# Two small-headed attentions with scores of 32 rows in rings of four, a reordered close, and alignment transfers from two queues

## The chip, the cores and the metric

The kernel runs on all 8 cores of one Trainium2 chip, on two dies of four cores (0 to 3 and 4 to 7). Each pair of cores works on one of four sequences; towards the end each core of a pair keeps one half of the 256 positions. No core waits for another. The metric is the device time in microseconds of the slowest core. Before the change three runs gave 350.47, 349.05 and 349.45 us (median 349.45).

## What is computed

One chain of eight blocks acts on `x`, of shape (4, 256, 128), each added to `x` after a layer norm. `c` is a context of the same shape.

```python
x = x + attention_L0(norm(x), c)          # 16 heads of 64
x = x + experts_L0(norm(x))               # 8 experts
x = x + attention_L1(norm(x), c, mask)    # 16 heads of 8, rotary, ALiBi, mask
x = x + experts_L1(norm(x))               # 16 experts, 32 tokens each
x = x + align_L2(c, norm(x))              # pairwise distances, dynamic time warping, path
x = x + experts_L2(norm(x))
x = x + attention_L3(norm(x), c, mask)    # 16 heads of 8, additive mask
x = x + ternary_L3(norm(x))               # quantised linear layer
```

L1 and L3 are ordinary softmax attentions with a head size of 8: `softmax(Q K^T * 8**-0.5 + bias) V`, then an output projection with a bias. L1 adds `-slope(h) * |i - j|` and the mask, L3 only a mask. The alignment fills a table row by row, `R[i,j] = D[i,j] + min(R[i-1,j], R[i,j-1], R[i-1,j-1])`, from the Euclidean distances D.

## The kernel before

Every engine runs a program written out by hand in the order of the blocks; the order within an engine is fixed, and semaphores join them. The three attentions share four functions, one for each engine: `att_pe` (TensorE), `att_act` (ScalarE), `att_dve` (VectorE) and `att_pool` (GpSimd). They are called with "a0" (`wide`, heads of 64), "a1" (L1) and "a3" (L3, `one`: 128 query rows, two heads to a unit).

A unit u is a 128x512 tile of scores. a1 has 16 units (a head each, 256 queries as two halves n), a3 has 8. A loop over pairs p works as a pipeline. In a1 and a3 it goes like this:

- GpSimd (line 540) multiplies the queries `qT` by a column of `hmask` that is nonzero in the 8 rows of one head, once for each of the 16 heads, into six slots of `qz`.
- TensorE, step p: the scores of pair p (line 354: four fp32 matmuls of 128 rows, 128 of weights, 256 moving columns, each of two passes), into one of four banks `scores_at[u % 4]`; then the transposes of the exponentials of pair p-1 (line 365, eight), into `bT[g % 2]`; then the values times the transposed exponentials of pair p-2 (lines 396, 390).
- VectorE, for each unit: adds bias and scale and takes the maximum in one instruction for each half (line 479), into `logit[:, u % 2]`, once the exponential of unit u-2 is done; then it copies the odd transpose out of its bank (line 489). After half the pairs and after all of them it forms the reciprocals of the sums and spreads them (lines 496 to 505).
- ScalarE: two exponentials for each unit with their sums (line 440), into `probs[:, u % 2]`, once the transpose of unit u-2 is done; then it copies the even transpose (line 450).
- TensorE brings the spread reciprocals over the array (line 414), ScalarE copies them (line 454), and VectorE multiplies (line 511, semaphore `_norm`). This happens once for each half of the heads, z = 0 and 1.
- The output projection (line 785 for a1, 1541 for a3) and its bias row (lines 788, 1542) follow when all of `att_pe` is done. VectorE adds the result to `x` (line 255).

a0 has its own order: its score matmuls take 64 rows, alternately rows 0 to 63 and 64 to 127 of the array.

Ahead of a1 and of a3 stand 13 and 10 matmuls of the identity (`keep_warm`, line 296) that compute nothing.

The alignment: VectorE computes distances in two halves of columns (lines 1100 to 1102). SyncE writes each half to DRAM (`skew`, line 1125), and then reads it back skewed, in 16 column blocks called lanes (line 1130): lane k, rows 0 to 63 ("near"), then for all lanes rows 64 to 127 ("far"). Each is a DMA of 8 KB in 64-byte runs. VectorE then runs 158 steps (lines 1154, 1160, 1164); lane k joins at step 2k. It waits for the near lanes in five groups: lane 0 before step 0, lanes 1 and 2 before step 2, 3 to 5 before 6, 6 to 10 before 12, 11 to 15 before 22; and for all the far ones before step 64.

## Time and profile before

| | |
|---|---|
| median of 3 runs | 349.45 us |
| the profiled execution | 349.61 us |
| span of its slowest core (core 1) | 347.7 us |
| spans of all cores | 344.4 to 347.7 us |
| TensorE matmul busy | 241.4 us (69%) |
| VectorE busy | 210.9 us (61%) |
| ScalarE, GpSimd busy | 98.8 us (28%), 26.3 us (8%) |
| attention L1, first scores to the addition | about 115.5 to 148.6 us |
| alignment, first lane issued to the last step | about 184.4 to 257 us |
| attention L3, first scores to the addition | about 322.3 to 340.4 us |

Times are of one profiled execution, counted from the start of the span of the core. PE is TensorE's matmul, PEld its weight load, DVE is VectorE, ACT is ScalarE, POOL is GpSimd, SP is SyncE, and SPq is its issue of DMAs. A busy share is a mean over blocks that have different limits, so the argument goes by stretches. PEclk is the granted clock of TensorE as a share of 2.4 GHz.

### The profile page before, as it was taken

To read this page: it belongs to the slowest core of one execution; us is meant where nothing else is said; L and a number is where in the kernel's file an instruction comes from. 1 tells how busy PE (TensorE), PEld (TensorE's weight loads), DVE (VectorE), ACT (ScalarE), POOL (GpSimd) and SP (SyncE) were. 2 spreads that over 40 slices of the span, in tenths; PEclk is the share of its full clock that TensorE was granted. 3 is DMA by queue.
4 is the path that set the end of the run, shared out by engine and by line. 5 is a ranking of instruction groups with operands and counts; after the bars stand their busy time and mean duration, and the time that the engine had idled before them with its cause. 6 is when DMAs were issued, how large, how long until landed. Compare 5 with 4: busy or idle time off the path is not lost.

```text
span 347.7 us, 5387 instructions; the slowest of 8 cores (344.4 to 347.7 us)
## 1 busy us (share of the span) xinstructions
PE 241.4 (69%) x1737; PEld 196.3 (56%) x1737; DVE 210.9 (61%) x1117; ACT 98.8 (28%) x289; POOL 26.3 (8%) x65
## 2 busy tenths in 40 slices
PE   5999999999999999798990000000090459899982
PEld 4676768799999777496790000000080219799751
DVE  0446663454434566447244799999999889543554
ACT  0437770422222377631434000000000001231560
POOL 1000000100000640011012000000000000001500
PEclk9988999999999999999996555555576557999996
DMA  7999999200001950000002110000010000000000
GB/s 180 275 347 250 293 338 303 66 0 2 0 2 47 266 174 0 2 3 0 2 3 38 11 13 1 1 0 1 18 23 0 0 0 3 0 3 2 0 3 8
DMA packets 16575, 23.25 MB, mean 67 GB/s; under 512 B 7513, under 2 KB 10209, under 8 KB 16162
## 3 DMA queue, kind: packets, MB, share of 16 engines
q1 hardware_dynamic: 16546, 22.90, 23.0%
q8 instruction: 14, 0.23, 0.3%
q14 instruction: 15, 0.12, 0.1%
HBM read 22.22 MB, written 0.33 MB: 65 GB/s over the span
## 4 chain that ended last, share of the span: by engine, by line
PE 52%; DVE 29%; issue 7%; ACT 4%; DMA 3%; SPq 2%; POOL 2%; POOLq 0%; DVEq 0%; ACTq 0%
PE bank L296 9%; PE bank L666 7%; DVE arena L1164 7%; PE bank L354 6%; DVE best L1160 6%; DVE best L1154 4%; PE bank L365 4%; PE bank L652 4%; DVE arena L1335 3%; PE bank L561 3%; PE bank L1426 2%; PE bank L384 2%; ACT probs L440 2%; PE bank L1437 2%; SPq L1130 2%
## 5 line engine op out<-in xcount | busy, mean ns | idle before, releaser
L296 PE MATMUL bank<-ident 128*128 128x128 f32 x360 | 51.5, 300 | 70.9 <-DVE arena L1164 69.1
L296 PEld LDWEIGHTS bank<-ident 128*128 128x128 f32 x360 | 48.2, 213 | 72.3 <-issue 69.4
L1154 DVE TENSOR_TENSOR best<-arena 64x16 f32<-64x16 f32 x158 | 26.7, 169 | 11.5 <-DMA arena<-dist_at 6.0
L354 PE MATMUL bank<-work 128*128 128x256 f32 (+1 forms) x160 | 32.5, 401 | 0.1
L666 PE MATMUL bank<-xnT,arena 128*128 128x256 f32 x128 | 29.2, 381 | 0.6 <-DVE work L733 0.6
L1164 DVE TENSOR_TENSOR_SCAN arena<-best,arena 64x17 f32<-64x17 f32 x158 | 29.2, 185 | 0.1
L440 ACT ACTIVATE probs<-logit,nmx 128x256 f32<-128x256 f32 x48 | 24.0, 501 | 17.0 <-DVE nmx L479 17.0
L354 PEld LDWEIGHTS bank<-work 128*128 128x128 f32 (+1 forms) x160 | 23.4, 193 | 5.8 <-issue 2.4
L289 POOL TENSOR_TENSOR rstd<-ve,neghalf 128x2 f32<-128x2 f32 (+1 forms) x8 | 5.2, 646 | 282.0 <-DVE ve L280 282.0
L666 PEld LDWEIGHTS bank<-xnT,arena 128*128 128x128 f32 x128 | 23.7, 190 | 3.9 <-DVE work L733 1.0
L365 PE MATMUL bank<-ident,probs 128*128 128x128 f32 x160 | 23.0, 281 | 3.7 <-ACT probs L440 2.2
L365 PEld LDWEIGHTS bank<-ident,probs 128*128 128x128 f32 x160 | 18.0, 142 | 10.0 <-ACT probs L440 7.1
L1160 DVE STREAM_SHUFFLE best<-arena 64x1 f32<-64x1 f32 x156 | 22.3, 143 | 0.0
L733 DVE TENSOR_TENSOR work<-probs,bank 128x512 f32<-128x512 f32 x16 | 11.0, 688 | 18.0 <-ACT probs L688 17.8
L1322 PE MATMUL bank<-arena 64*64 64x256 bf16 x31 | 9.1, 416 | 17.0 <-DVE arena L1306 11.9
L1277 ACT COPY logit<-bank 32x256 f32<-32x256 f32 x1 | 0.4, 361 | 70.5 <-PE bank L1268 70.5
L479 DVE CUSTOM_DVE_ANT_0 logit<-bank,dmask 128x256 f32<-128x256 f32 x32 | 11.8, 421 | 10.9 <-DVEq L232 6.6
L440 ACT ACTIVATE probs<-bank,nmx 128x256 f32<-128x256 f32 x32 | 15.0, 478 | 9.9 <-DVE nmx L468 9.9
L688 ACT ACTIVATE probs<-bank 128x512 f32<-128x512 f32 x16 | 9.6, 597 | 27.2 <-PE bank L666 27.2
L1335 DVE SCALAR_TENSOR_TENSOR arena<-arena,bank 64x256 bf16<-64x256 bf16 x31 | 14.6, 472 | 3.0 <-PE bank L1322 0.9
L1322 PEld LDWEIGHTS bank<-arena 64*64 64x64 bf16 x31 | 3.3, 144 | 23.0 <-issue 12.3
L540 POOL TENSOR_TENSOR work<-work,hmask 128x256 f32<-128x256 f32 (+1 forms) x32 | 15.1, 506 | 13.2 <-PE bank L354 6.7
(284 smaller groups left out, 398.8 us busy)
## 6 DMA issues: line engine op xcount, KB each, us to landing
arena<-w_g SPq DMA_DIRECT2D x1, 2176.0 KB, 12.8
arena<-w_u SPq DMA_DIRECT2D x1, 2176.0 KB, 19.4
arena<-w_d SPq DMA_DIRECT2D x1, 2176.0 KB, 23.4
arena<-w_w SPq DMA_DIRECT2D x1, 2048.0 KB, 18.8
arena<-w_gate SPq DMA_DIRECT2D x1, 1792.0 KB, 13.8
arena<-w_up SPq DMA_DIRECT2D x1, 1792.0 KB, 18.7
arena<-w_wk SPq DMA_DIRECT2D x1, 512.0 KB, 5.6
arena<-w_wv SPq DMA_DIRECT2D x1, 512.0 KB, 7.1
```

Of the source, the lines that this page charges most:

```text
L296: pe.matmul(bk[:, 0:P], ident[:, :], ident[:, :], start=True, stop=True)
L354: last = pe.matmul(scores_at[u % 4][:, n * S:(n + 1) * S], qh, kh, start=True, stop=True)
L365: last = pe.transpose(bT[g % 2][:, (m * 2 + n) * P:(m * 2 + n + 1) * P], probs[:, g % 2, n * S + m * P:n * S + (m + 1) * P], ident[:, :])
L440: last = act.activation(probs[:, u % 2, lo:hi], src, ACT.Exp, bias=nmx[:, 2 * u + n:2 * u + n + 1], scale=1.0 if wide else -1.0, accum_out ...
L540: pool.tensor_tensor(qz[:, o:o + qw], qT[:, 0:qw], hmask[:, masks + h:masks + h + 1].to_broadcast([P, qw]), ALU.mult).then_inc(sm_[a + "_q ...
L652: last = pe.matmul(bO[e % 2][:, t * D:(t + 1) * D], hid[:, (e % 2) * 1024 + c * S + t * P:(e % 2) * 1024 + c * S + (t + 1) * P], f0d[:, (e ...
L666: last = pe.matmul(bk[n % 2][:, c * S:(c + 1) * S], wt[:, o:o + P], xnT[:, :], start=True, stop=True)
L1154: dve.tensor_tensor(best[:, s % 2, 1:BW], cost3[:, s, 1:BW], cost3[:, s, 0:W], ALU.min).then_inc(sm_["best_ready"], 1)
L1160: dve.stream_shuffle(best[:, (s + LAG - 1) % 2, 0:1], cost3[:, s, W:BW], [LANES - 1, *range(LANES - 1)]).then_inc(sm_["best_ready"], 1)
L1164: dve.tensor_tensor_scan(cost3[:, s + 1, :], best[:, s % 2, :], dskew[:, s * BW:(s + 1) * BW], FAR, ALU.min, ALU.add).then_inc(sm_["forwar ...
L1322: pe.matmul(table_at(n), pick[:, s * Q:(s + 1) * Q], span_r[:, (SR - 1) % 2, 1:1 + S], start=True, stop=True) \
L1335: dve.scalar_tensor_tensor(out=hit, in0=own, scalar=jseg[:, s:s + 1], in1=table_at(n), op0=ALU.is_equal, op1=ALU.mult, accum_out=jseg[:, s ...
```

## The change

Three things are put together.

1. Scores of 32 rows in a1 and a3. The columns of the query and key weights are permuted on the host, so that unit u finds its 8 rows inside rows 32(u % 4) to 32(u % 4) + 31; the other 24 of these rows are zeroed by a mask. Four masked copies of the queries are enough (`att_pool` now issues 4 multiplications, not 16), and a score matmul takes 32 rows of the array. `logit` and `probs` become rings of four (two new buffers of each in `more`). TensorE issues the scores of pairs 0 and 1 at once and then keeps a step further ahead: step p issues the scores of pair p+1. a0 keeps its order and its rings of two.
2. The close of a1 and a3. `row_sums(1)` stands before the last odd copy on VectorE instead of after it, `normalise(0)` before the odd copy of its step; the first half of the output projection with the bias row (`out_half(pe, a, 0)`) is issued inside the loop (step 8 of a1, step 5 of a3), and only the second half is left behind the last normalisation.
3. Near lanes from two queues. SyncE issues the even ones, ScalarE the odd ones (`near(act, 1)`, after ScalarE's bias-add of the keys of L3 and before its copy of the values of L3). The far ones stay on SyncE.

```diff
-        qz = qT[:, 512:512 + NQ * S]
+        qz = qT[:, 512:512 + 4 * S]
...
+        probs_at = [probs[:, 0, :], probs[:, 1, :], more[:, 0:512], more[:, 512:1024]]
+        logit_at = [logit[:, 0, :], logit[:, 1, :], more[:, 1024:1536], more[:, 1536:2048]]
...
+        def out_half(pe, a, z):
+
+            wo = {"a1": wvo1[:, P:3 * P], "a3": wvo3[:, D:3 * D]}[a]
+            pe.wait_ge(sm_[a + "_norm"], z + 1)
+            for t in range(1 if a == "a3" else T):
+                if z == 0:
+                    brow = {"a1": 2, "a3": 4}[a]
+                    pe.matmul(y_at[t], ones[0:1, 0:P], rows[0:1, brow * P:(brow + 1) * P], start=True, stop=False)
+                last = pe.matmul(y_at[t], cx[:, z * S + t * P:z * S + (t + 1) * P],
+                                 wo[:, z * D:(z + 1) * D], start=False, stop=z == 1)
+            return last
...
+            ring = 2 if wide else 4
+
+            def scores(p):
+                if not wide:
+                    pe.wait_ge(sm_[a + "_q"], 2 * (p // 2) + 2 if one else p // 2 + 1)
+                if p >= 2:
+
+                    pe.wait_ge(sm_[a + ("_exp" if wide else "_nmax")], 2 * p - 2)
+                for n in range(2):
+                    for i in range(2):
+                        u = 2 * p + i
+                        h, t = part(a, u, n)
+                        if wide:
+                            r = i * HS0
+                            qh = qT[r:r + HS0, p * S + n * P:p * S + (n + 1) * P]
+                            kh = kT[r:r + HS0, p * S:(p + 1) * S]
+                        else:
+                            r = u % 4 * 32
+                            o = (u // 4 * 2 + n if one else u // 4) * qw + t * P
+                            qh, kh = qz[r:r + 32, o:o + P], kT[r:r + 32, 0:S]
+                        last = pe.matmul(scores_at[u % 4][:, n * S:(n + 1) * S], qh, kh, start=True, stop=True)
+                        if n == 1:
+                            last.then_inc(sm_[a + "_scores"], 1)
+
             for p in range(NP + 2):
-                if p < NP:
-                    if not wide:
-
-                        pe.wait_ge(sm_[a + "_q"], (4 if one else 2) * (p + 1))
-                    if p >= 2:
-
-                        pe.wait_ge(sm_[a + ("_exp" if wide else "_nmax")], 2 * p - 2)
-                    for n in range(2):
-                        for i in range(2):
-                            u = 2 * p + i
-                            h, t = part(a, u, n)
-                            if wide:
-                                r = i * HS0
-                                qh = qT[r:r + HS0, p * S + n * P:p * S + (n + 1) * P]
-                                kh = kT[r:r + HS0, p * S:(p + 1) * S]
-                            else:
-                                o = (h % slots) * qw
-                                qh, kh = qz[:, o + t * P:o + (t + 1) * P], kT[:, 0:S]
-                            last = pe.matmul(scores_at[u % 4][:, n * S:(n + 1) * S], qh, kh, start=True, stop=True)
-                            if n == 1:
-                                last.then_inc(sm_[a + "_scores"], 1)
+                if wide:
+                    if p < NP:
+                        scores(p)
+                elif p == 0:
+                    scores(0)
+                    scores(1)
+                elif p < NP - 1:
+                    scores(p + 1)
+                if not wide and p == NP + int(one):
+
+                    pe.wait_ge(sm_[a + "_nmax"], 2 * NP)
+                    out_half(pe, a, 0)
                 if 1 <= p <= NP:
...
-                                                    probs[:, g % 2, n * S + m * P:n * S + (m + 1) * P], ident[:, :])
+                                                    probs_at[g % ring][:, n * S + m * P:n * S + (m + 1) * P], ident[:, :])
...
-                        if p >= 1:
-
-                            act.wait_ge(sm_[a + "_pt"], u - 1)
+                        if u >= ring:
+
+                            act.wait_ge(sm_[a + "_pt"], u - ring + 1)
                         for n in range(2):
                             lo, hi = n * S, (n + 1) * S
-                            src = scores_at[u % 4][:, lo:hi] if wide else logit[:, u % 2, lo:hi]
-                            last = act.activation(probs[:, u % 2, lo:hi], src, ACT.Exp,
+                            src = scores_at[u % 4][:, lo:hi] if wide else logit_at[u % 4][:, lo:hi]
+                            last = act.activation(probs_at[u % ring][:, lo:hi], src, ACT.Exp,
                                                   bias=nmx[:, 2 * u + n:2 * u + n + 1], scale=1.0 if wide else -1.0,
                                                   accum_out=sums[:, 2 * u + n:2 * u + n + 1])
...
+            def row_sums(z):
+                dve.wait_ge(sm_[a + "_exp"], NP * (z + 1))
...
+            def normalise(z):
+                dve.wait_ge(sm_[a + "_pv"], NP // 2 * (z + 1))
+                dve.wait_ge(sm_[a + "_rinv"], z + 1)
...
-                    if u >= 2:
-
-                        dve.wait_ge(sm_[a + "_exp"], u - 1)
+                    if u >= 4:
+
...
+                if not wide and p == NP:
+                    row_sums(1)
+                if not wide and p == NP // 2 + 2:
+                    normalise(0)
                 if 1 <= p <= NP:
...
+                    if p == NP // 2:
+                        row_sums(0)
+                    if p == NP + 2:
+                        normalise(1)
...
-            for h in range(H):
-                if h >= slots:
-                    pool.wait_ge(sm_[a + "_scores"], (h - slots) // (2 if one else 1) + 1)
-                o = (h % slots) * qw
-                pool.tensor_tensor(qz[:, o:o + qw], qT[:, 0:qw],
-                                   hmask[:, masks + h:masks + h + 1].to_broadcast([P, qw]),
+            for m in range(4):
+                pool.tensor_tensor(qz[:, m * qw:(m + 1) * qw], qT[:, 0:qw],
+                                   hmask[:, masks + m:masks + m + 1].to_broadcast([P, qw]),
                                    ALU.mult).then_inc(sm_[a + "_q"], 1)
 
...
-            attn_out(pe, 1, wvo1[:, P:3 * P], 2, "y1_out")
+            out_half(pe, "a1", 1).then_inc(sm_["y1_out"], 1)
...
+        def near(eng, q):
+
             eng.wait_ge(sm_["dpad_set"], 1)
-
-            def lane(k, u):
-                o = (LAG * k + u * NEAR) * BW
-                return eng.dma_start(v3(dskew[k:Q:LANES, o:o + NEAR * BW], BW)[:, :, 1:BW],
-                                     dist_at[:, u * NEAR:(u + 1) * NEAR, k * W:(k + 1) * W])
-
             for n, (lo, hi) in enumerate(SKEW):
                 for k in range(lo, hi):
-                    eng.wait_ge(sm_[f"dist_out{k * W // P}"], 16)
-                    lane(k, 0).then_inc(sm_[f"skew{n}"], 16)
+                    if k % 2 == q:
+                        eng.wait_ge(sm_[f"dist_out{k * W // P}"], 16)
+                        lane(eng, k, 0).then_inc(sm_[f"skew{n}"], 16)
+
+        def far(eng):
             for k in range(K):
-                lane(k, 1).then_inc(sm_["lower"], 16)
+                lane(eng, k, 1).then_inc(sm_["lower"], 16)
...
             act.activation(kT[:, 0:S], bO[1][:, 0:S], ACT.Identity, bias=qb3[:, 1:2])
+            near(act, 1)
             values_act(act, 2).then_inc(sm_["p3_act"], 1)
...
-            skew(sp)
+            dist_out(sp)
+            near(sp, 0)
+            far(sp)
...
+    group, slot, e = np.arange(P) // 32, np.arange(P) // HS % 4, np.arange(P) % HS
+    head1, head3 = 4 * slot + group, 8 * (slot // 2) + 2 * group + slot % 2
+    of1, of3 = head1 * HS + e, head3 * HS + e
...
-    on_head = (np.arange(P)[:, None] // HS == np.arange(H)[None]) * -HS ** -0.5
-    hmask = np.concatenate([on_head, on_head / np.array(SLOPES)], axis=1)
+    on_slot = (slot[:, None] == np.arange(4)[None]) * -HS ** -0.5
+    hmask = np.concatenate([on_slot, on_slot / np.array(SLOPES)[head1][:, None]], axis=1)
...
+    q1, k1 = g["L1_xattn_Wq"].T[:, of1], g["L1_xattn_Wk"].T[:, of1]
+    bq1, bk1 = g["L1_xattn_bq"][of1], g["L1_xattn_bk"][of1]
```

## Rows read from the trace of the kernel before

**Rows 1.** The page's chain of work that ended last, share by engine.

```profile
PE 52%; DVE 29%; issue 7%; ACT 4%; DMA 3%; SPq 2%; POOL 2%; POOLq 0%; DVEq 0%; ACTq 0%
```

**Rows 2.** Busy time by stretch: engines in order, granted clock, DMA share, GB/s.

```profile
35.00:40.00 5.00, 5.00 (x40) 3.60 (x40) 3.14 (x8) 3.93 (x16) 0.00 (x0) 1.00 1.00 288
115.50:148.60 33.10, 30.60 (x221) 22.59 (x221) 18.76 (x84) 23.14 (x75) 8.06 (x14) 1.00 0.32 98
188.00:192.00 4.00, 0.00 (x0) 0.00 (x0) 2.71 (x29) 2.42 (x3) 0.00 (x0) 0.50 0.18 12
252.00:256.00 4.00, 3.77 (x18) 3.80 (x19) 3.65 (x38) 0.00 (x0) 0.00 (x0) 0.50 0.12 26
322.20:340.40 18.20, 16.21 (x144) 12.22 (x142) 9.69 (x44) 10.64 (x38) 4.20 (x12) 1.00 0.00 1
```

**Rows 3.** Timeline of PE, one step of a1: start us, us, line, shapes.

```profile
127.49 1.99 PE L354 MATMUL bank<-work 128*128 128x256 f32 x8
129.32 1.04 PE L365 MATMUL bank<-ident,probs 128*128 128x128 f32 x8
130.85 1.99 PE L354 MATMUL bank<-work 128*128 128x256 f32 x8
```

**Rows 4.** Timeline of PE, scores and transposes of a0.

```profile
31.74 1.13 PE L354 MATMUL bank<-work 64*128 64x256 f32 x8
32.81 1.09 PE L365 MATMUL bank<-ident,probs 128*128 128x128 f32 x8
```

**Rows 5.** Timeline of ACT, one pair of a1.

```profile
126.71 0.51 ACT L440 ACTIVATE probs<-logit,nmx 128x256 f32<-128x256 f32 x1 [0.81 <-DVE nmx L479]
...
127.71 0.56 ACT L450 COPY probsT<-bank 128x512 f32<-128x512 f32 x1
128.18 0.51 ACT L440 ACTIVATE probs<-logit,nmx 128x256 f32<-128x256 f32 x1
```

**Rows 6.** Timeline of PE, DVE and ACT, the opening of a1.

```profile
112.43 3.06 PE L296 MATMUL bank<-ident 128*128 128x128 f32 x26
115.55 3.69 PE L354 MATMUL bank<-work 128*128 128x256 f32 x16
...
117.28 0.42 DVE L479 CUSTOM_DVE_ANT_0 logit<-bank,dmask 128x256 f32<-128x256 f32 x1 [3.21 <-DVEq L232]
...
118.24 0.51 ACT L440 ACTIVATE probs<-logit,nmx 128x256 f32<-128x256 f32 x1 [5.52 <-DVE nmx L479]
```

**Rows 7.** Timeline of ACT, DVE and PE, the close of a1.

```profile
143.13 0.19 ACT L440 ACTIVATION_READ_ACCUMULATOR probs<-logit,nmx 128x1 f32 x1
...
144.07 0.69 DVE L489 COPY work<-bank 128x512 f32<-128x512 f32 x1 [2.05 <-PE bank L365]
...
145.45 0.66 PE L414 MATMUL bank<-ident,rwide 128*64 128x128 f32 x8 [0.84 <-DVE rwide L505]
...
146.74 0.42 DVE L511 TENSOR_TENSOR work<-bank,rinv 128x256 f32<-128x256 f32 x1 [1.35 <-PE bank L396]
...
147.86 0.71 PE L788 MATMUL bank<-rows,ones 1*128 1x128 f32 x4
...
148.61 0.49 DVE L255 TENSOR_TENSOR xb<-xb,bank 128x128 f32<-128x128 f32 x2 [1.44 <-PE bank L788]
```

**Rows 8.** Timeline of ACT and DVE, the close of a3.

```profile
335.65 0.19 ACT L440 ACTIVATION_READ_ACCUMULATOR probs<-logit,nmx 128x1 f32 x1
...
340.44 0.29 DVE L255 TENSOR_TENSOR xb<-xb,bank 128x128 f32<-128x128 f32 x1 [0.99 <-PE bank L1542]
```

**Rows 9.** Lanes: one line's instructions (ns min/median/max, first and last start), waits, timeline.

```profile
L1130 SPq DMA_DIRECT2D arena<-dist_at x32: 484/574/1009, 184.4 to 205.6; - x32
...
L1154 DVE TENSOR_TENSOR best<-arena x158: 167/169/171, 187.4 to 256.4; 64x16 f32<-64x16 f32 x158
...
DVE best L1154 <- DMA arena<-dist_at: 6.0, 4, 3.5
...
194.86 0.17 DVE L1154 TENSOR_TENSOR best<-arena 64x16 f32<-64x16 f32 x1 [1.38 <-DMA arena<-dist_at]
```

More of the change, by code:

```diff
@@ L31 @@
 C0 = H * HS0 // P
-NQ = 6
 E0, F0 = 8, 512
@@ L129, in build @@
         cost = take((STEPS + 1) * BW)[0:Q]
+        more = take(4 * 512)
         at[:] = N0, N0 + N1
@@ L420, in att_act @@
             wide = a == "a0"
+            ring = 2 if wide else 4
             NP = NU[a] // 2
@@ L479, in att_dve @@
                         last = dve.tensor_tensor_reduce(
-                            out=logit[:, u % 2, lo:hi], in0=scores_at[u % 4][:, lo:hi],
+                            out=logit_at[u % 4][:, lo:hi], in0=scores_at[u % 4][:, lo:hi],
                             in1=bias[:, t * S:(t + 1) * S], scale=slopes[h], scalar=3e38, op0=ALU.add, op1=ALU.min,
@@ L778, in values_act @@
             return last
-        def attn_out(pe, k, wo, brow, name_y):
-            for z in range(2):
-                pe.wait_ge(sm_[f"a{k}_norm"], z + 1)
-                for t in range(T):
-                    pe.matmul(y_at[t], cx[:, z * S + t * P:z * S + (t + 1) * P],
-                              wo[:, z * D:(z + 1) * D], start=(z == 0), stop=False)
-            for t in range(T):
-                last = pe.matmul(y_at[t], ones[0:1, 0:P], rows[0:1, brow * P:(brow + 1) * P], start=False, stop=True)
-            last.then_inc(sm_[name_y], 1)
         def l1_pair(pe, bk, wt, src):
@@ L1538, in l3_pe @@
             att_pe(pe, "a3")
-            for z in range(2):
-                pe.wait_ge(sm_["a3_norm"], z + 1)
-                pe.matmul(y_at[0], cx[:, z * S:z * S + P], wvo3[:, (z + 1) * D:(z + 2) * D], start=z == 0, stop=False)
-            pe.matmul(y_at[0], ones[0:1, 0:P], rows[0:1, 4 * P:5 * P], start=False, stop=True) \
-                .then_inc(sm_["y3_out"], 1)
+            out_half(pe, "a3", 1).then_inc(sm_["y3_out"], 1)
         def l3_act(act):
```

61 lines of the change are left out of this document (28 added, 33 removed).

## The prediction

> **What bounds the kernel now.** I read the cores first: their spans lie between 344.4 and 347.7 us, with nothing that sets one die apart, so the page's core 1 can be taken. Then the chain of waits [rows 1]: over half of it is TensorE, a good quarter VectorE. The shares mix eight blocks, so next the stretches that the change touches [rows 2]. In a1 (115.5 to 148.6) TensorE is busy 30.60 of 33.10 us, ScalarE 23.14, VectorE 18.76. TensorE bounds it, with ScalarE not far behind; that second number is what limits the gain. In a3 it is 16.21 of 18.20. In the first steps of the alignment TensorE does nothing and VectorE, which bounds that block, is busy only 2.71 of 4.00 us: it waits for lanes. The timeline of each engine then gives the terms.
>
> All sums are made against the profiled execution: 349.61 us, span 347.7, 1.9 around it. The median of the runs shown is 0.16 lower.
>
> **Part 1, scores of 32 rows, in a1.** Before, a step of a1 takes 130.85 - 127.49 = 3.36 us [rows 3], and its scores hold TensorE for 129.32 - 127.49 = 1.83. Transposes and values are the other 1.53. There are 8 steps. No row shows a 32-row score matmul. The nearest is a0's, with 64 rows in two alternating groups, the same 256 moving columns and the same eight passes: 32.81 - 31.74 = 1.07 [rows 4]. The new kernel alternates in the same way (row groups 0 and 32, or 64 and 96), so I take 1.07. The bounds: 1.83 (no gain) and half of a0's 1.07, 0.54, were four groups to run together; inside a pair only two do, hence a0's value. a0's transposes stand in the same kind of sequence, so whatever a change of the array's shape costs is in its 1.07. The new step on TensorE is 1.07 + 1.53 = 2.60.
>
> ScalarE needs for a pair two units of exponentials, 127.71 - 126.71 = 1.00 each, and a copy of 128.18 - 127.71 = 0.47: 2.47 [rows 5]. VectorE's 18.76 us over 8 pairs are 2.3 with all extras [rows 2]. So TensorE at 2.60 and ScalarE at 2.47 are nearly level, and the ring of four with scores a step ahead has to hide the way between them: scores, maximum, exponential, transpose.
>
> The opening. The scores start as TensorE's warm-up passes end (112.43 + 3.06 = 115.49, first score at 115.55) [rows 6], and that stays: that GpSimd has only one mask to make before them, where it had two, brings nothing. The first unit is complete after three of four matmuls: before 3 x 0.46 = 1.37, and VectorE starts at 117.28, 0.36 behind it. Now 3 x 0.27 = 0.80, so VectorE starts at 116.7 and the first exponential, 118.24 - 117.28 = 0.96 later, at 117.7.
>
> From there I follow the pairs. ScalarE alone: 16 units of 1.00, 7 copies of 0.47 and one copy of the reciprocals of 0.35 (estimate; 256 columns, where the 512 of a transpose take 0.47) end at 117.7 + 19.6 = 137.3. TensorE alone: steps 0 and 1 end at about 120.4 (the second transpose waits for the exponential of unit 1), then five steps of 2.60 and 0.6 for spreading the reciprocals, so step 7, which has no scores, begins at 134.0. Each waits a little for the other. `row_sums(0)` takes VectorE about 0.8 (in rows 7 what lies between the copy's end and line 414: 145.45 - 144.07 - 0.61 = 0.77), which delays the maxima of pair 5 and its exponential by about half a microsecond. With these the last exponential ends at 138.1. Before: 143.13 + 0.19 = 143.32 [rows 7]. That is 5.2 us.
>
> **Part 2, the close, in a1.** Before, from the end of the last exponential to the addition: 148.61 - 143.32 = 5.29 [rows 7]. Row sums (0.77) and the spreading by line 414 (0.66, about 0.57 without its drain) lie one behind the other between the last transpose copy and the last values; both now run while the last transpose and its copy are made. `row_sums(1)` stands ahead of the last copy, which waits for it by some 0.1. The bias row (0.71 with drain at 147.86) leaves the end too, and what is left there is the second half of the projection: 0.65 saved. The cost is on TensorE's queue: `out_half(pe, a, 0)` is 8 passes, 1.2 us, ahead of the transposes of units 14 and 15; the exponential of unit 15 ends about when it is done, and I count 0.3 for it. Saved: 0.77 + 0.57 + 0.65 - 0.1 - 0.3 = 1.6. a1 gains 5.2 + 1.6 = 6.8; with 0.1 for the rinv copy I take 6.7. Bounds: 7.5 if ScalarE never waits (137.3 for 138.1), 5.0 if each of the 8 pairs loses 0.2 to waits.
>
> What is late next is ScalarE's padding of the lanes' table at the end of a1 (line 1108); it runs beside the layer norm now and will do so then.
>
> **a3.** Four pairs of the same kind. The opening is the same, 0.5 earlier. By the same chain the exponential of unit 7 ends at 324.3 + 8 x 1.00 + 3 x 0.47 = 333.7, against 335.65 + 0.19 = 335.84 [rows 8]: 2.1. The tail before is 340.44 - 335.84 = 4.60. Here VectorE has `row_sums(1)`, `normalise(0)` and the last copy in a row, so the copy is later by some 0.7; row sums (0.46, by half the columns), line 414 (0.4) and the bias row (0.5) go; and part of the 0.7 was on the path before. Left over is 1.0. Together 3.1; bounds 2.2 and 3.6.
>
> **Part 3, the lanes.** Line 1130 issues 32 lanes between 184.4 and 205.6: 21.2 / 31 = 0.68 us each. VectorE waits four times, 6.0 us, of which 3.5 before its first step [rows 9]. The first wait stays: lane 0 is issued when the second half of the distances is out, on the same queue. The other three, 2.5 us, are what there is to gain. Lane 10 releases step 12 at 194.86, step 0 began at 187.4, so the lanes land every (194.86 - 187.4) / 10 = 0.75 us. A step without a wait takes (256.4 - 187.4 - 2.5) / 157 = 0.42, so step 12 could begin at 187.4 + 5.1 = 192.5. With lanes landing every r us the wait left in all is 10r - 5.1 up to r = 0.85: 2.4 at 0.75, 1.1 at 0.62, nothing at 0.51.
>
> Two queues halve the time of issue, to 0.34 a lane. But lanes land every 0.75 where they are issued every 0.68, so issue is not all that holds them. On the other side the DMA engines are busy by only 0.18 of their time there [rows 2]. The ends are no gain (r = 0.75) and all of 2.4 (r under 0.51); below nothing, lane 0 can land later when lane 1 goes beside it, by up to one landing interval, 0.75. I take the middle, 1.2. ScalarE's eight issues, some 5 us, stand before the values of L3, which nobody reads until line 1266 at about 259: free.
>
> The Trainium skill ("DMA: Bandwidth & Descriptors", "Issuing engines are not separate DMA queues") says that DMAs from several engines run on the same 16 DMA engines, and that only the sequencer's time of issue is saved. The landing interval above the issue interval speaks for it here. By that rule alone part 3 gives next to nothing; it is the first rival below.
>
> **The sum.** 6.7 + 3.1 + 1.2 = 11.0. 349.6 - 11.0 = 338.6, and with the runs' 0.16 below the profiled one 338.5.
>
> **The rivals.**
> - *The lanes land no sooner.* For: 0.75 against 0.68. Against: the share of 0.18. Parts 1 and 2 remain, 9.8: 339.7.
> - *The ring does not hide the way.* VectorE takes `normalise(0)` before an odd copy, and that waits for ScalarE's copy of the reciprocals, which stands behind two exponentials; until the odd copy is made, TensorE cannot use that bank again. For: TensorE and ScalarE are within 5% of each other, so every such wait shows. Against: both have a pair in hand. Price: two turns of the ring, 2.7 in a1 and 1.1 in a3: a gain of 11.0 - 3.8 = 7.2, 342.3.
> - *32-row scores take what 128-row ones take.* For: the columns are the same, and only the alternation of groups saves. Against: a0 does it with 64. Then the step stays at 3.36; what remains is the close (1.9 and 1.1) and the lanes (1.2): 345.3.
> - *Slower: the clock of TensorE falls in a1.* Now it is 1.00 there with TensorE busy 92% [rows 2]. The new step leaves it waiting, with a quarter of the rows in use. At the lower of the two levels, 1.2 GHz, 18 passes take 3.77 us (0.21), at 2.4 GHz 26 take 3.06 (0.118) [rows 2, 6]: a factor of 1.78. The step would be 4.6 for 3.36, over 8 and 4 steps 15 us more, less 4.2 for close and lanes: 360. It decides from a step over 3.36, that is from a mean clock of about 0.8 (between 2.60 at 1.00 and 4.6 at 0.50). Against: a0 with its 64-row scores stands at 1.00, and so does a3, whose gaps are the wider ones [rows 2]. The Trainium skill ("TensorE: Matmul & The Clock Gate", Part 1) ties the clock to how busy TensorE has been; no row here shows it falling in a stretch this full.
> - *It doesn't do what it says*: part 1 would, if the scores waited for masks. They don't: four masks are done before the second pair needs them.
>
> **How the numbers follow.** The forecast 338.5 has 0.45, the lanes that gain nothing 0.25, the ring that hides too little 0.15, scores that stay dear 0.08, the clock 0.04; 0.03 is left for parts that cancel. The range: below, all upper bounds (7.5 + 3.6 + 2.4 = 13.5, 336.0; I go to 335.6); above, 343.0 takes in the second rival. That leaves out 15%. A difference of 0.5%, 1.7 us, is about what a measurement of this kernel can tell from none. Faster 0.93, within it 0.03, slower 0.04.
>
> **What would show it.** In a1, line 354 with shape 32*128 and 1.1 us for eight passes (rival 3: 2.0); a step of 2.6 between the transposes; the last exponential of a1 22.5 us after the first score matmul (now 27.8) and the addition 3.8 after it (5.3). In a3 a gain of 3 between first score and addition. In the lanes, VectorE's waits for DMA falling from 6.0 to about 4.8 (rival 1: 6.0). A granted clock under 1.00 in a1, or a1 shorter by less than 4 us, would make the prediction wrong.

## The result and the profile after

The changed kernel takes 348.4 us (median of 34 runs, 343.8 to 350.5), the kernel before 349.4 (34 runs): a ratio of 0.9929, 95% interval 0.9909 to 0.9948. By the ratio the gain is 0.7%, about 2.5 us; by the medians it is 1.0 us, 0.3%. The ratio compares fast runs alone, and leaves out as slow the eleven longest runs of the changed kernel, whose length may well be the very fault described below, so 1.0 us is the safer figure. Forecast were 11.0 us, and the time is far outside the range given. The profiled execution of the changed kernel is one of its better ones: 346.27 us, span 344.5.

The runs e9 to e11 were made on a chip on which both kernels took longer (the kernel before 354.49 us). In their traces two to four cores run the experts at a granted clock of about 0.81. So these three are read by ratio and by stretch. Two cores of e5's profiled execution show the same 0.81.

The spans come first, because the time is that of the slowest core. The view of all cores, changed kernel:

```profile
core 0: 341.9 us, clock 0.832
core 1: 340.0 us, clock 0.831
core 2: 338.7 us, clock 0.830
...
core 4: 344.5 us, clock 0.833
core 5: 343.2 us, clock 0.833
...
```

They spread over 5.8 us, and every mean clock is 0.01 to 0.02 lower than before. From the first maximum to the addition, a1 took 31.33 us on every core before. Now it takes 25.7 on cores 1 to 3, 28.65 on 6 and 7, and 31.8 on 0, 4 and 5: no gain at all on three cores. a3 took 16.46 before; now 14.53 on five cores, and 17.5 to 17.8 on cores 1, 2 and 3. Each core has lost in exactly one of the two.

The windows say what differs (columns: stretch, its length and PE busy, PEld, DVE, ACT, POOL, granted clock, DMA share, GB/s). Core 4 in a1 and a3, then core 1:

```profile
118.00:128.00 10.00, 9.74 (x44) 6.62 (x46) 5.38 (x27) 7.17 (x27) 0.00 (x0) 0.51 0.72 241
320.00:327.00 7.00, 5.23 (x48) 3.71 (x47) 4.37 (x22) 4.52 (x18) 0.21 (x1) 1.00 0.01 2
...
118.00:128.00 10.00, 10.00 (x88) 6.37 (x87) 8.02 (x36) 9.46 (x36) 0.00 (x0) 1.00 0.52 191
320.00:327.00 7.00, 7.00 (x42) 4.96 (x40) 4.52 (x21) 4.64 (x18) 0.00 (x0) 0.50 0.00 1
```

The granted clock is 0.5 in one of the two attentions, at 1.2 GHz, where before it was 1.00 in both [rows 2]. TensorE is 97 to 100% busy there and issues half the passes (44 for 88). What the engine did just before stands in its timeline, core 4 first, then core 1 (start us, us, line, shapes, passes):

```profile
112.18 3.06 PE L296 MATMUL bank<-ident 128*128 128x128 f32 x26
115.17 1.16 PE L368 MATMUL bank<-work 32*128 32x256 f32 x16
118.25 2.08 PE L368 MATMUL bank<-work 32*128 32x256 f32 x8 [1.92 <-DVE nmx L530]
120.26 1.97 PE L393 MATMUL bank<-ident,probs 128*128 128x128 f32 x8
122.16 2.08 PE L368 MATMUL bank<-work 32*128 32x256 f32 x8
127.08 2.08 PE L368 MATMUL bank<-work 32*128 32x256 f32 x8
...
113.29 1.16 PE L368 MATMUL bank<-work 32*128 32x256 f32 x16
116.37 1.13 PE L368 MATMUL bank<-work 32*128 32x256 f32 x8 [1.92 <-DVE nmx L530]
121.30 1.13 PE L368 MATMUL bank<-work 32*128 32x256 f32 x8
122.36 1.09 PE L393 MATMUL bank<-ident,probs 128*128 128x128 f32 x8
123.95 1.13 PE L368 MATMUL bank<-work 32*128 32x256 f32 x8
```

Both cores do the same. The scores of the first two pairs, 3.69 us before [rows 6], now take 1.16, and then TensorE stands idle for 1.92 us, until VectorE's maxima (line 530) free the banks for the third pair. On core 1 the clock stays, and a step is 123.95 - 121.30 = 2.65 us. On core 4 it falls, and a step is 127.08 - 122.16 = 4.92. It is back at 1.00 only at about 131.8.

On core 4, from the first score on, the account against core 1 of before [rows 6 to 8] is: a1 nothing (33.10 for 33.06), lanes 1.4 shorter (71.42 for 72.86 from the last distance to the last forward step), the way from there to a3 0.5 shorter, a3 1.9 shorter (with its first score 2.3), and 1.0 longer behind the last addition, where the write of the result took 3 us for 2. That last is no part of the change: it is so on three cores of this execution, and on three of e6, whose kernel has none of it. Together 2.8 of the 3.2 us between the spans; core 4 also started its scores 0.4 earlier.

### The profile page after: what moved, and what is told of

Its sections match the earlier page's. It is cut to its first block, busy times and chain, and to the rows that moved or that the text cites. A ratio compares the mean times of both kernels' runs of the same rounds, so it can differ in the third digit from the quotient of the medians.

```text
span 344.5 us, 5362 instructions; the slowest of 8 cores (338.7 to 344.5 us)
## 1 busy us (share of the span) xinstructions
PE 236.2 (69%) x1737; PEld 188.1 (55%) x1737; DVE 210.9 (61%) x1117; ACT 98.8 (29%) x289; POOL 15.0 (4%) x41
## 4 chain that ended last, share of the span: by engine, by line
PE 52%; DVE 30%; issue 8%; ACT 4%; DMA 4%; POOL 1%; ACTq 1%; POOLq 0%; DVEq 0%; SPq 0%
PE bank L296 8%; PE bank L699 7%; DVE arena L1193 7%; DVE best L1189 6%; PE bank L368 5%; PE bank L393 5%; DVE best L1183 5%; PE bank L685 4%; DVE arena L1364 3%; PE bank L594 3%; PE bank L1455 2%; PE bank L412 2%; PE bank L1466 2%; DMA arena<-w_wk 2%; ACT probs L469 1%
## 5 line engine op out<-in xcount | busy, mean ns | idle before, releaser
L296 PE MATMUL bank<-ident 128*128 128x128 f32 x360 | 50.7, 298 | 69.4 <-DVE arena L1193 67.6
L368 PE MATMUL bank<-work 32*128 32x256 f32 (+1 forms) x160 | 23.0, 440 | 3.7 <-DVE nmx L530 3.7
L393 PE MATMUL bank<-ident,probs 128*128 128x128 f32 x112 | 18.0, 302 | 2.2 <-ACT probs L469 1.8
L368 PEld LDWEIGHTS bank<-work 32*128 32x128 f32 (+1 forms) x160 | 14.2, 205 | 9.3 <-issue 7.2
L393 PEld LDWEIGHTS bank<-ident,probs 128*128 128x128 f32 x112 | 13.4, 152 | 8.5 <-ACT probs L469 4.4
L721 ACT ACTIVATE probs<-bank 128x512 f32<-128x512 f32 x16 | 9.6, 598 | 27.8 <-PE bank L699 27.8
L685 PEld LDWEIGHTS bank<-arena,work 128*128 128x128 f32 x128 | 15.5, 192 | 0.4
L685 PE MATMUL bank<-arena,work 128*128 128x128 f32 x128 | 15.4, 275 | 0.0
L469 ACT ACTIVATE probs<-logit,nmx 128x256 f32<-128x256 f32 x24 | 12.0, 502 | 11.3 <-DVE nmx L530 11.3
## 6 DMA issues: line engine op xcount, KB each, us to landing
arena<-w_up SPq DMA_DIRECT2D x1, 1792.0 KB, 16.6
```

The source lines that it names most:

```text
L296: pe.matmul(bk[:, 0:P], ident[:, :], ident[:, :], start=True, stop=True)
L368: last = pe.matmul(scores_at[u % 4][:, n * S:(n + 1) * S], qh, kh, start=True, stop=True)
L393: last = pe.transpose(bT[g % 2][:, (m * 2 + n) * P:(m * 2 + n + 1) * P], probs_at[g % ring][:, n * S + m * P:n * S + (m + 1) * P], ident[: ...
L469: last = act.activation(probs_at[u % ring][:, lo:hi], src, ACT.Exp, bias=nmx[:, 2 * u + n:2 * u + n + 1], scale=1.0 if wide else -1.0, acc ...
L685: last = pe.matmul(bO[e % 2][:, t * D:(t + 1) * D], hid[:, (e % 2) * 1024 + c * S + t * P:(e % 2) * 1024 + c * S + (t + 1) * P], f0d[:, (e ...
```

## The experiments

The theory T: the idle stretch that the short opening leaves on TensorE lets the granted clock fall, and that takes back what the 32-row scores gained. The rivals: passes of 32 rows do not hold the clock, idle stretch or not; or something else in the new steps is slow. "Warm" in a label means that the stretch is filled with matmuls that compute nothing.

**e1, the gap filled.**

```diff
                     scores(0)
                     scores(1)
+                    keep_warm(pe, bT[0], 8)
```

> The changed kernel with 8 matmuls of the identity (16 passes) after the scores of pairs 0 and 1, in a1 and a3, where TensorE waits 1.9 us for the first maxima. Theory T (the wait in the opening lets the clock fall on some cores, and that takes the gain back): the granted clock is 1.00 all through a1 and a3 on all eight cores, first maximum to addition is 25.7 us in a1 and 14.5 in a3 on every core (changed kernel: 25.7 to 31.8 and 14.5 to 17.8), the cores lie within 3 us of each other, and the kernel takes 340 to 341.5 us. Rival A (score matmuls of 32 rows use too little of the array to hold the clock): the clock still falls on some cores, later in a1, and the time stays above 345. Rival B (the fillers cost what they save): clock held, but the opening is longer by over 0.5 us.

Measured: 340.96 us, ratio 0.9754 (0.973 to 0.9779). a1 takes 25.7 and a3 14.53 us on all eight cores, whose spans lie between 336.3 and 339.0. Timeline of PE and a window, core 4:

```profile
114.59 1.16 PE L368 MATMUL bank<-work 32*128 32x256 f32 x16
115.68 2.05 PE L296 MATMUL bank<-ident 128*128 128x128 f32 x16
117.67 1.13 PE L368 MATMUL bank<-work 32*128 32x256 f32 x8
...
120.00:125.00 5.00, 5.00 (x48) 3.14 (x46) 4.20 (x19) 5.00 (x19) 0.00 (x0) 1.00 1.00 331
```

The eight matmuls compute nothing, stand where TensorE was idle, and cost the third pair nothing: 117.67 - 114.59 = 3.08 us after the first score, on core 4 of the changed kernel 118.25 - 115.17 = 3.08. They are worth 7 us. This kernel is faster than both.

**e2, filled in a1 alone.**

```diff
+                    if not one:
+                        keep_warm(pe, bT[0], 8)
```

> The same 8 filler matmuls in a1 only. Theory T: a1 at 25.7 us and clock 1.00 on all cores; a3 keeps falling on some cores (14.5 or 17.5), so the slowest core is about 3 us above e1: 343 to 344.5 us. Rival A: a1 falls too.

Measured: 343.14 us, ratio 0.9824 (0.9795 to 0.9852). a1 takes 25.7 us on all cores; a3 14.5 on three and 17.0 to 17.7 on five. Core 5, a3:

```profile
314.88 1.16 PE L368 MATMUL bank<-work 32*128 32x256 f32 x16
317.81 1.67 PE L368 MATMUL bank<-work 32*128 32x256 f32 x8 [1.77 <-DVE nmx L532]
...
318.00:328.00 10.00, 10.00 (x56) 7.26 (x54) 5.57 (x29) 7.17 (x27) 0.00 (x0) 0.51 0.00 1
```

Each attention has a fault of its own, and the filler cures the one in which it stands. The a3 part costs about 2 us, the a1 part about 5 (348.4 against 343.1).

**e3, the lanes alone**, on the kernel before.

```diff
-            skew(sp)
+            dist_out(sp)
+            near(sp, 0)
+            far(sp)
...
             act.activation(kT[:, 0:S], bO[1][:, 0:S], ACT.Identity, bias=qb3[:, 1:2])
+            near(act, 1)
```

> The kernel before with part 3 alone (odd near lanes issued by ScalarE). In the trace of the changed kernel the wait before step 0 is 0.4 to 1.3 us longer and the stretch of the 158 steps 1.3 us shorter. Theory (the lanes share the few DMA engines that serve them, so lane 0 lands later and the sum of both is what is gained): 0.7 us faster than before, ratio 0.998. Rival (issue was the limit): 2.0 to 2.4 us faster, 0.994. Rival (nothing but noise): 1.000.

Measured: 348.81 us for 349.23, ratio 0.9991 (0.9975 to 1.0007): no difference that can be told, so it does not decide between the expected 0.7 us and nothing; it does exclude the 2 us of the first rival. From the last distance to the last forward step the mean over the cores falls from 72.8 to 72.4 us.

**e4, an idle stretch put into the kernel before.**

```diff
-            keep_warm(pe, bT[0], 13)
+            keep_warm(pe, bT[0], 5)
             pe.wait_ge(sm_["p1_dve"], 2)
```

> The kernel before, its 128-row scores and rings of two unchanged, with 5 instead of 13 filler matmuls ahead of a1, so that TensorE waits about 1.9 us for the first mask. Theory T (an idle stretch of this length is enough, whatever the scores are): on some of the cores the granted clock falls to 0.50 early in a1 and a1 is 5 to 10 us longer there, on others it stays 31.3; the slowest core 5 to 10 us slower than before. Rival A (only sparse 32-row scores let it fall): clock 1.00, a1 31.3 us and the time as before, 349.4.

Measured: 349.12 us, ratio 0.9994 (0.9978 to 1.001), all eight cores at 1.00, a1 at 31.3 us. The expectation missed. Core 6, timeline and window (its clock is the third number from the end):

```profile
113.85 3.69 PE L354 MATMUL bank<-work 128*128 128x256 f32 x16 [1.83 <-POOL work L540]
...
113.00:119.00 6.00, 4.67 (x23) 3.72 (x24) 2.54 (x13) 2.46 (x9) 5.31 (x10) 1.00 1.03 285
```

1.83 us of idle with 3.69 us of full passes behind it did nothing, where 1.92 with light passes on both sides did. This left open whether idle time was the cause at all. Four further runs take that apart.

**e5, the gap filled with passes of 32 rows.**

```diff
+                    for _ in range(8):
+                        pe.matmul(bT[0][:, 0:P], ident[0:32, :], ident[0:32, :], start=True, stop=True)
```

> The changed kernel with eight matmuls of the identity behind scores(0) and scores(1) of both small-headed attentions, as in e1, but with the identity's first 32 rows only (K = 32, one row group). It fills the same 1.9 us of wait for the maximum, and leaves three quarters of the array's rows without work. Theory T (the idle stretch between the opening's score passes and the third pair's lets the granted clock fall): the clock holds 1.00 on all cores, a1 takes 25.7 us from the first maximum to the addition on all eight, the time is that of e1, 340.5 to 341.5 us. Rival T2 (passes of 32 rows weigh little for the clock, so the stretch counts as light whether it is busy or not): some cores fall as in the changed kernel, with 28.6 to 31.8 us in a1 or 17.5 us in a3, and the time is 344 to 349 us.

Measured: 343.78 us, ratio 0.9828 (0.9803 to 0.9854). Core 0's timeline in a1, then core 2's in a3, with a window:

```profile
114.21 1.94 PE L380 MATMUL bank<-ident 32*128 32x128 f32 x16
116.32 1.13 PE L368 MATMUL bank<-work 32*128 32x256 f32 x8 [0.17 <-DVE nmx L532]
...
321.24 1.97 PE L380 MATMUL bank<-ident 32*128 32x128 f32 x16
323.21 1.13 PE L368 MATMUL bank<-work 32*128 32x256 f32 x8
...
324.70:331.50 6.80, 6.80 (x43) 4.92 (x41) 3.74 (x16) 4.89 (x18) 0.00 (x0) 0.50 0.00 1
```

In fifteen of the sixteen cases (eight cores, two attentions) it is T's outcome: a1 takes 25.7 us on all eight cores, a3 14.5 on seven. The sixteenth is the rival T2's. On core 2, which came to a3 at a clock of 0.81, the clock was 1.00 during the fillers and then fell to 0.50 from 324.7 to 331.5, though TensorE had not stood idle: from 320.07 to 324.3 it had made 32-row passes, scores, fillers and scores, and then begun its transposes. a3 took 16.6 us there. The 0.81 alone does not explain it: core 3 came to a3 so too and held, and so did four cores of e10. So fillers of 32 rows hold the clock nearly always, but not always, and idle time is not needed for a fall. By time e5 is 2 to 3 us above e1. Two cores that ran the experts at 0.81 explain much of that for the profiled execution (347.3 us). In the others (342.7 to 343.8) one or two cores took some 340 to 342; a fall like core 2's would do it, but no trace of them exists, so it stays open.

**e6, a longer idle stretch in the kernel before.**

```diff
-            keep_warm(pe, bT[0], 13)
             pe.wait_ge(sm_["p1_dve"], 2)
```

> The kernel before without the 13 matmuls of the identity ahead of a1, so that TensorE stands idle for about 3 to 3.5 us ahead of the first score passes of 128 rows, instead of 1.83 us in e4, and both with 3.7 us of dense 128-row passes behind. Theory T in its plain form (idle length alone decides): some cores fall to 0.50 in a1, whose length goes from 31.3 us to 33 us or more there, and the time is 351 to 357 us. Rival T3 (an idle stretch that dense 128-row passes follow does not matter; it takes the sparse 32-row passes and waits on both sides of it, as in the changed kernel): all eight cores keep 31.3 us, and the time is 349.0 to 349.5 us.

Measured: 351.2 us, ratio 1.0056 (1.0036 to 1.0076). Core 2:

```profile
114.90 5.34 PE L354 MATMUL bank<-work 128*128 128x256 f32 x16 [2.95 <-POOL work L540]
...
113.00:118.00 5.00, 3.10 (x7) 2.52 (x8) 0.43 (x2) 0.00 (x0) 3.58 (x7) 0.68 1.02 298
```

Behind 2.95 us of idle the clock fell on all eight cores, although the passes are those of 128 rows (5.34 us for the burst instead of 3.69), and was at 1.00 again after 3 to 4 us. So an idle stretch next to 128-row passes does it too, if it is longer than e4's, and the rival T3 is refuted. Both expectations had a wrong size: five cores lost nothing behind the first maximum (31.3 us), three 0.4 to 0.8. From the first score to the addition all eight lost 1.2 to 1.4 of the 2 us, most of it in the burst itself.

**e10, half of the filler.**

```diff
                     scores(1)
+                    keep_warm(pe, bT[0], 4)
```

> e1 with four matmuls of the identity instead of eight behind the opening's scores, so that the idle stretch ahead of the third pair's scores is about 1.3 us instead of 1.92 (changed kernel) or under 0.2 (e1). Theory T with a shorter wait: the clock holds on all cores, as it did behind 1.83 us of idle in e4, and the time is that of e1, 340.5 to 341.5 us. Rival: any gap next to passes of 32 rows lets it fall on some cores, with 28 us or more in a1 there, and the time is 343 to 348 us.

Measured: ratio 0.9769 (0.9751 to 0.9788), as good as e1 within the intervals. a1 takes 25.7 and a3 14.5 us on all eight cores. Core 0:

```profile
114.94 1.16 PE L296 MATMUL bank<-ident 128*128 128x128 f32 x8
116.93 1.13 PE L368 MATMUL bank<-work 32*128 32x256 f32 x8 [0.83 <-DVE nmx L531]
```

0.83 us of idle next to 32-row passes, with full passes ahead of it, does no harm. The rival, that any gap lets the clock fall on some cores, missed.

**e11, the same filler ahead of the opening.**

```diff
+                    keep_warm(pe, bT[0], 8)
                     scores(0)
                     scores(1)
```

> The changed kernel with the same eight matmuls of the identity ahead of scores(0) instead of behind scores(1): as much dense work more as in e1, but the idle stretch of about 1.9 us stays. Theory T (the idle stretch is the cause): some cores fall to 0.50 in a1 or a3 as in the changed kernel, time 345 to 350 us, about 1 to 2 us of it the later start. Rival (it is the amount of dense work around the opening that decides, wherever it stands): clock 1.00 on all cores, a1 25.7 us on all eight, time 341.5 to 343.5 us.

Measured: 349.78 us for the profiled execution and 355.1 to 357.4 for the other four, beside 354.49 of before. With that spread there is no ratio, and the stretches decide. a1 takes 25.7 us on cores 0, 1, 3 and 5, 28.6 on 2, 6 and 7, and 31.8 on 4; a3 is at 16.2 to 17.3 on six cores. Core 6:

```profile
115.02 1.16 PE L368 MATMUL bank<-work 32*128 32x256 f32 x16
118.10 1.13 PE L368 MATMUL bank<-work 32*128 32x256 f32 x8 [1.92 <-DVE nmx L531]
120.55 2.08 PE L368 MATMUL bank<-work 32*128 32x256 f32 x8
...
120.00:125.00 5.00, 5.00 (x27) 3.17 (x25) 2.50 (x10) 4.21 (x15) 0.00 (x0) 0.50 0.70 263
```

As much dense work as in e1, with the idle stretch left in place, and the clock falls as in the changed kernel. So it is not the amount of dense work that cures, but its place in the stretch.

**e7, e1 with the lanes on one queue.**

```diff
-            dist_out(sp)
-            near(sp, 0)
-            far(sp)
+            skew(sp)
...
-            near(act, 1)
```

> e1 with the lanes back on SyncE alone: changes 1 and 2 with the eight matmuls behind the opening's scores. What part 3 is worth inside the good kernel: in the traces of the kernel before and the changed one the distances' end to the last forward step shortened by 0.7 us, and part 3 alone on the kernel before by 0.4 us. Expected 341.4 us (341.2 to 341.8). If the forecast's 1.2 us held, 342.2 us.

Measured: 341.35 us for e1's 340.96, ratio 0.9799 (0.9761 to 0.9837) for 0.9754: the difference, 0.4 us, is as expected but within the intervals. From the last distance to the last forward step it takes 72.6 us in the mean, e1 72.3. Of the size of the forecast's 1.2 there is nothing.

**e8, e1 with the old close**: `row_sums(1)` and `normalise(0)` back behind the odd copy, and

```diff
-                if not wide and p == NP + int(one):
-                    pe.wait_ge(sm_[a + "_nmax"], 2 * NP)
-                    out_half(pe, a, 0)
...
+            out_half(pe, "a1", 0)
             out_half(pe, "a1", 1).then_inc(sm_["y1_out"], 1)
```

> e1 with the close of the kernel before in a1 and a3: row_sums(1) and normalise(0) behind the odd copies again, both halves of the output projection behind the last normalisation. The forecast priced the reordered close of a1 at 1.6 us; a3 with it at about 1 us. If so: a1 27.3 us from the first maximum to the addition instead of 25.7, a3 15.5 instead of 14.5, time 343.0 to 343.6 us. Rival: the close hides behind something else and only the out-projection's first half (some 0.5 us in each) counts: 341.8 to 342.2 us.

Measured: 343.78 us, ratio 0.9883 (0.9837 to 0.9928). a1 takes 27.24 us (six cores; 27.8 on two) for 25.7, a3 14.8 for 14.53. Core 4, a1:

```profile
136.77 0.19 ACT L466 ACTIVATION_READ_ACCUMULATOR arena<-arena,nmx 128x1 f32 x1
...
142.46 0.48 DVE L255 TENSOR_TENSOR xb<-xb,bank 128x128 f32<-128x128 f32 x2 [1.65 <-PE bank L337]
```

The close is worth 1.5 us in a1, as forecast (1.6), and only 0.3 in a3, where 1.0 was expected. The four times, 342.1 to 347.8 us, spread too far to size it. The two cores with 27.8 us show one thing more. Core 0, window:

```profile
141.00:145.00 4.00, 4.00 (x22) 4.00 (x22) 1.56 (x9) 0.99 (x1) 0.90 (x5) 0.57 0.03 6
```

The old close leaves TensorE idle for 0.75, 0.28 and 0.85 us between its last steps (core 4: busy 6.99 of the 9 us from 134 to 143), and on cores 0 and 3 the clock fell to 0.50 behind them, from about 141 to 145. The kernel before has the same waits (0.86, 0.28 and 0.84 us) behind its 128-row scores, and held on all eight. With the new close, whose half projection fills part of this, it fell there on no core of e1.

**e9, each lane in two halves.**

```diff
-                    if k % 2 == q:
-                        eng.wait_ge(sm_[f"dist_out{k * W // P}"], 16)
-                        lane(eng, k, 0).then_inc(sm_[f"skew{n}"], 16)
+                    eng.wait_ge(sm_[f"dist_out{k * W // P}"], 16)
+                    half_lane(eng, k, q).then_inc(sm_[f"skew{n}"], 16)
```

> e1 with each near lane as two DMAs of 4 KB, one for each direction: SyncE issues direction 0 and ScalarE direction 1 of all sixteen, and VectorE waits for both. Theory L (a lane is slow because its descriptors go to two or three of the 16 DMA engines, so that a lane takes 0.5 to 0.8 us whatever queue issues it, and halves handed in side by side spread it): the distances' end to the last forward step gets 1 us shorter than in e1 (71 us instead of 72), and the time is 339.8 to 340.3 us. Rival L2 (twice as many issues, each at its own cost, undo the spreading; or halves go to the same engines): no gain, 340.8 to 341.8 us.

Measured: ratio 0.9758 (0.9739 to 0.9778), equal to e1's. Issue durations (ns min/median/max), core 6:

```profile
L1160 ACTq DMA_DIRECT2D arena<-dist_at x16: 577/603/608, 176.1 to 185.7; - x16
L1160 SPq DMA_DIRECT2D arena<-dist_at x16: 582/600/802, 176.1 to 186.0; - x16
```

Lane 0 lands sooner (the first forward step comes 3.5 us after the last distance, e1 4.5 in the mean), but the sixteen lanes take 10.5 us to hand out, nearly the 11.0 of one queue before, and the forward steps from first to last take 69.2 us for 67.8. The whole is 72.6 us in the mean, e1 72.3. Rival L2 holds: a half of 4 KB takes as long to issue (0.60) as a whole lane did alone (0.57).

## Why the prediction was wrong, step by step

**The step that failed** is the fourth rival's: "the clock of TensorE falls in a1", held at 0.04, because "a0 with its 64-row scores stands at 1.00, and so does a3, whose gaps are the wider ones". The argument compared mean busy shares over whole stretches. The clock fell behind one place, the opening, which the text had walked through: it let "steps 0 and 1 end at about 120.4", without writing down when the burst ends and when the third pair may begin. By its own figures VectorE starts 1.15 us after the first score and needs four maxima of 0.42 [rows 6], so the third pair may begin after 2.8 us; the burst ends after 2 x 1.07 = 2.1 [rows 4], or after 1.07 with four groups together. That is 0.7 to 1.8 us of idle where before the 3.69 us burst [rows 6] covered the wait. The measured 1.92 lies a little above. The mechanism also had the wrong shape. It was priced as a lower clock over all steps, 15 us. The trace shows it for 7 to 14 us in one attention of each core, at a price of 3.0 or 6.1 us in a1, or about 3 in a3. e1, e10 and e11 show that it is the unfilled stretch of the opening that does it, and e2 that the two attentions are independent. By e6 a longer stretch does it next to 128-row passes too, and by e5 a stretch filled with 32-row passes did it once in sixteen. So both idle time and light passes count; how they add up is open.

The Trainium skill ("TensorE: Matmul & The Clock Gate", Part 1) says that the clock is gated down unless the array has been busy of late, and that the watch runs free of the kernel, so that one kernel measures differently from run to run. The trace agrees that the same program differs: behind the same 1.92 us, cores 1 to 3 kept 1.00 and core 4 fell. It agrees on the gating behind idle time, and core 2 of e5 fell with TensorE busy all the time in the profile's count, though with 32-row passes alone.

**Size of the burst.** The prediction gives none; its term for a pair makes it 2 x 1.07. Measured are 1.16 for sixteen passes, where eight alone take 1.13 (rows of core 1 above). Four row groups work side by side; the prediction had "half of a0's 1.07, were four groups to run together" as a bound, and applied it to a pair and not to the opening, where all four are in flight. The Trainium skill ("TensorE: Matmul & The Clock Gate", Part 3) says that matmuls on distinct 32-row tiles run concurrently; by that rule, as an estimate, the opening's burst takes 1.07 us and not 2.14. The trace agrees with 1.16.

**Part 1 in a1, where the clock held.** Right: score passes 1.06 for 1.07, a step of 2.65 for 2.60, the last exponential 22.7 us after the first score for 22.5 (before 27.8). Gain 5.05 for 5.2; but with the old close (e8) the last exponential ends 23.05 us after the first score, so some 0.3 of this gain belongs to part 2. On core 1 of the changed kernel:

```profile
135.82 0.19 ACT L469 ACTIVATION_READ_ACCUMULATOR arena<-arena,nmx 128x1 f32 x1
136.24 1.04 PE L393 MATMUL bank<-ident,arena 128*128 128x128 f32 x8
137.31 0.69 DVE L544 COPY work<-bank 128x512 f32<-128x512 f32 x1 [0.54 <-PE bank L393]
140.30 0.48 DVE L255 TENSOR_TENSOR xb<-xb,bank 128x128 f32<-128x128 f32 x2 [0.80 <-PE bank L337]
```

The exponential ends at 136.01 and the first score stood at 113.29.

**Part 2 in a1.** The addition comes 4.29 us after the last exponential, forecast 3.8, before 5.29 [rows 7]. The mis-sized term is the 0.3 for `out_half(pe, a, 0)` on TensorE's queue: the transposes of both units wait behind it and start at 136.24, and the odd copy comes 137.31 - 136.01 = 1.30 us after the exponential, where before it came after 144.07 - 143.32 = 0.75 [rows 7]. e8 puts the whole close at 1.5, since the old one also ends the exponential later: the total of 1.6 was nearly right, its split was not, and part 1 alone gave 33.06 - 28.55 = 4.5 us (e8, first score to addition, six cores) for 5.2. a1 in all: 33.06 to 27.01 us from first score to addition, 6.05 for 6.7.

**a3.** 18.18 to 15.84 us on core 4 (first score 320.35, addition 336.19), 2.3 for 3.1, near the lower bound given. The last exponential gained 1.8 for 2.1, the close 0.56 for 1.0. Core 4, the close, and last the copy of before (core 1):

```profile
331.96 0.19 ACT L469 ACTIVATION_READ_ACCUMULATOR arena<-arena,nmx 128x1 f32 x1
332.89 0.69 DVE L544 COPY work<-bank 128x512 f32<-128x512 f32 x1
333.74 0.48 PE L336 MATMUL bank<-rows,ones 1*128 1x128 f32 x2
334.57 0.66 PE L418 MATMUL bank<-work 128*32 128x128 f32 x16
336.19 0.29 DVE L255 TENSOR_TENSOR xb<-xb,bank 128x128 f32<-128x128 f32 x1 [0.58 <-PE bank L337]
...
336.59 0.69 DVE L489 COPY work<-bank 128x512 f32<-128x512 f32 x1 [2.05 <-PE bank L365]
```

Row sums and `normalise(0)` stand between the exponential and the last copy, as the prediction said, but they cost nothing: the copy starts 332.89 - 332.15 = 0.74 us after the exponential, where before it started after 336.59 - 335.84 = 0.75 [rows 8]. They run beside the last transposes. The mis-sized terms are others. The prediction counted the bias row's 0.5 as saved and nothing for `out_half(pe, a, 0)`. In a3 it stands ahead of the last values (line 418) on TensorE's queue. The last copy ends at 333.58, and the values start only at 334.57, behind bias row and half projection, 0.83 us of TensorE. So little is left of the close (0.3 by e8).

**Part 3.** Forecast 1.2, measured 0.7 in the changed kernel, 0.4 in e3, 0.3 to 0.4 between e7 and e1. The mis-sized term is "two queues halve the time of issue, to 0.34 a lane". One queue of before, core 1, and the two of the changed kernel, core 4:

```profile
L1130 SPq DMA_DIRECT2D arena<-dist_at x17: 557/574/1009, 184.4 to 195.4; - x17
...
L1153 SPq DMA_DIRECT2D arena<-dist_at x13: 502/806/1321, 184.1 to 194.9; - x13
L1153 ACTq DMA_DIRECT2D arena<-dist_at x8: 486/1008/1331, 184.2 to 191.3; - x8
```

With both queues at work an issue takes 0.8 to 1.0 us instead of 0.57: ScalarE's eight last 8.22 us, SyncE's first ten 8.78, so eighteen lanes in 8.8, 0.49 each. VectorE's waits for DMA fell from 5.9 to 5.0 us in the mean of the cores (forecast 6.0 to 4.8), and the forward steps from first to last took 67.5 us in the mean for 68.9. But the first step came 0.7 later (4.6 us behind the last distance for 3.9): lane 0 lands later when lane 1 goes beside it, the cost "below nothing" that the prediction named and put at up to 0.75. The Trainium skill ("DMA: Bandwidth & Descriptors", "Issuing engines are not separate DMA queues") says that further issuers save only the time of issue; the trace agrees, and here even that time was saved only in part.

**What follows for the sum.** With the clock held, the pieces are 6.05 + 2.3 + 0.4 to 0.7, some 9 us; e1 is 8.3 us faster than before by the medians (349.23 - 340.96), 8.7 by the spans. So 11.0 was 2 to 3 us too much, and that alone would have been within the range. The clock took the other 7.

## What to carry to other kernels

When a burst of matmuls gets shorter, write down when it ends and when the next matmul may start: that new idle time, and not the mean busy share, told here what the clock did. Filling such a gap with matmuls that compute nothing cost nothing here, since the engine would have waited anyway. They have to stand in the gap, not ahead of it, and full ones held the clock at the opening in every case, 32-row ones in all but one. And where the time is that of the slowest of eight cores, a fault that hits each core only sometimes is paid nearly always (in the changed kernel's profiled execution five cores lost in a1, three in a3), so look at the same stretch on every core before believing the one that is shown.

## What the runs showed of the hardware

- Behind the same 1.92 us of idle in a1 the granted clock fell towards 0.50 on five cores and stayed 1.00 on three; behind 1.77 us in a3 it fell on these three and stayed on the five; behind 2.95 us (e6) it fell on all eight; behind 0.83 (e10) or with none left (e1), fillers of 128 rows in both, on none. Behind 1.83 us followed by 3.69 us of 128-row passes it stayed on all eight (e4). Whether there the 128-row passes helped or the slightly shorter stretch was not tried apart.
- In the old close behind 32-row scores (e8) it fell on two of eight cores, behind idle stretches of 0.75, 0.28 and 0.85 us.
- With fillers of 32 rows and under 0.2 us of idle (e5, eight cores in two attentions) it stayed in fifteen cases and fell in one, to 0.50 for 6.8 us, with TensorE busy in all of that time and for some time before.
- With full passes behind it the clock came back after 3 to 4 us (e6); with the 32-row scores of a1 it took 13.7 us on core 4, though TensorE was busy for 13.54 of them (6.8 us on cores 6 and 7).
- Sixteen fp32 passes of 256 columns over four groups of 32 rows take 1.16 us, eight over two groups 1.13.
- Two queues that issue 8 KB DMAs of 64-byte runs side by side slow each other's issue, from 0.57 to 0.8 and 1.0 us in the median; with 4 KB halves both stay at 0.60.
